# Moving VectorE's projection adds and inverse sums, and GpSimd's sines, within the quad of an attention loop

### Which function is being tuned?

```python
q = rms_norm(hidden_states @ q_a_w, q_a_ln_w) @ q_b_w          # 32 heads, 128 plain + 64 rotary
ckv = hidden_states @ kv_a_w
q_rot = apply_rope(q_rot, pos); k_rot = apply_rope(k_rot, pos)
scores = (q_pass . k_pass + q_rot . k_rot) * scale             # causal
p = jax.nn.softmax(scores, axis=-1)
out = (p @ v) @ o_w
...
x = x + attention(layernorm(x))
x = x + wkv(time_decay, time_first, layernorm(x), ctx_2048)
x = x + moe(layernorm(x))
```

### What was edited?

GpSimd, in its quad loop, does the sine of job `n + 5` before it scales the probabilities of quad `n`; before, it did so after. VectorE adds a projection half to `x` at the head of the quad after the one in which it did so, and takes the query parts of job `n + 6` before it inverts the sums of quad `n`. TensorE's, ScalarE's and the DMA queues' orders are as they were.

```diff
@@ GpSimd @@
             for n in range(NQ + 2):
                 c, k = n // BQ, n % BQ
+                if n + LEAD - 1 < NQ:
+                    take_sine(n + LEAD - 1)
                 if n < NQ:
                     scale_probs(n)
-                if n + LEAD - 1 < NQ:
-                    take_sine(n + LEAD - 1)
@@ VectorE @@
             for n in range(NQ + 2):
                 c, k = n // BQ, n % BQ
+                for m in range(KT):
+                    if (n - 1) % BC == Y_SLOTS[m] and BC < n <= NQ:
+                        add_outputs((n - 1) // BC - 1, m)
+                if n + LEAD < NQ:
+                    take_query(n + LEAD)
                 if n < NQ:
                     invert_sums(n)
-                if n + LEAD < NQ:
-                    take_query(n + LEAD)
                 if n + 1 < NQ:
                     negative_max(n + 1)
...
-                for m in range(KT):
-                    if k % BC == Y_SLOTS[m] and BC <= n < NQ:
-                        add_outputs(n // BC - 1, m)
                 for w, part in wave_parts(DVE_SLOTS, n):
                     dve_part(w, part)
```

### Where does the old version spend its time?

How to read it: one execution, slowest core, us unless ns; L and a number is a source line. 1 busy time by engine, 2 the same in 40 slices (tenths; PEclk the granted TensorE clock), 3 DMA queues, 4 the chain that set the end, 5 groups by cost and what they waited for, 6 DMA issues and landing times.

```text
span 1059.4 us, 17349 instructions
## 1 busy us (share of the span) xinstructions
PE 932.8 (88%) x5249; PEld 705.9 (67%) x5249; DVE 692.2 (65%) x1432; ACT 497.5 (47%) x1691; POOL 565.7 (53%) x537
## 2 busy tenths in 40 slices
PE   5999699999998988998987999898978879988992
PEld 3668567767666766776765667676746657768982
DVE  1155756666679779769779767878645685544543
ACT  1312255555554564554554556455446364335550
POOL 1102444555566586676567577667538854423441
PEclk9987799999998999998999999899898989999995
DMA  9994256665543344342432453342112212113327
GB/s 286 271 263 126 64 150 208 195 184 163 154 127 85 97 131 117 101 131 80 128 106 80 115 177 103 102 134 69 45 41 79 78 31 70 51 51 111 111 82 247
DMA packets 79353, 130.95 MB, mean 124 GB/s; under 512 B 10624, under 2 KB 47936, under 8 KB 79264
## 3 DMA queue, kind: packets, MB, share of 16 engines
q1 hardware_dynamic: 62800, 82.76, 28.0%
q0 software_dynamic: 16464, 47.10, 14.3%
HBM read 71.98 MB, written 41.06 MB: 107 GB/s over the span
## 4 chain that ended last, share of the span: by engine, by line
PE 42%; POOL 20%; issue 15%; DVE 14%; ACT 4%; DMA 4%; SPq 0%; POOLq 0%; DVEq 0%; ACTq 0%
PE ps L1424 38%; POOL qa L642 7%; POOL p L647 4%; DMA qs<-qt 3%; PE ps L1542 2%; DVE qt L859 2%; DVE nmax L865 2%; ACT p L1273 1%; DVE ps L1099 1%; POOL hs L692 1%; POOL wo L714 1%; POOL actl L743 1%; DVE qa L856 1%; POOL e2b L668 1%; PE ps L1833 1%
## 5 line engine op out<-in xcount | busy, mean ns | idle before, releaser
L647 POOL TENSOR_TENSOR p<-p,pinv 128x512 f32<-128x512 f32 x128 | 133.0, 1039 | 205.1 <-DVE pinv L872 204.8
L1273 ACT ACTIVATE p<-ps,nmax 128x128 f32<-128x128 f32 x512 | 180.8, 367 | 113.9 <-DVE nmax L865 111.7
L642 POOL TENSOR_TENSOR qa<-qa,qs 128x512 f32<-128x512 f32 x128 | 163.3, 1276 | 49.0 <-DMA qs<-qt 48.9
L1424 PEld LDWEIGHTS ps<-ka,qa 128*128 128x128 f32 x1024 | 139.8, 198 | 3.6
L1424 PE MATMUL ps<-ka,qa 128*128 128x128 f32 x1024 | 138.5, 280 | 0.0
L1287 ACT ACTIVATE oTh<-ps 128x256 fp32r<-128x256 f32 x128 | 49.1, 384 | 188.3 <-PE ps L1424 188.3
L1424 PE MATMUL ps<-qn1h,mw 128*128 128x512 f32 x256 | 115.5, 451 | 9.6 <-DVE mw L779 6.5
L856 DVE TENSOR_TENSOR qa<-ps,rope 128x512 f32<-128x512 f32 x128 | 87.3, 682 | 51.5 <-PE ps L1424 51.0
L1424 PE MATMUL ps<-pT,ckv 128*64 128x256 f32 x512 | 86.0, 415 | 30.4 <-ACT pT L1280 30.1
L1273 ACT ACTIVATION_READ_ACCUMULATOR p<-ps,nmax 128x1 f32 x512 | 105.0, 205 | 0.0
L1424 PE MATMUL ps<-oTh,wo 128*128 128x512 f32 x256 | 100.6, 434 | 1.7 <-DVE oTl L877 0.9
(11 more groups left out here) (233 smaller groups left out, 1971.1 us busy)
## 6 DMA issues: line engine op xcount, KB each, us to landing
mw<-mws POOLq DMA_DIRECT2D x24, 1024.0 KB, 5.6
hs<-hrow SPq DMA_DIRECT2D x64, 258.0 KB, 7.9
qs<-qt SPq DMA_DIRECT2D x256, 64.0 KB
wo<-wos POOLq DMA_DIRECT2D x24, 512.0 KB, 4.0
mws<-mw SPq DMA_DIRECT2D x8, 1024.0 KB, 8.1
raw_m<-in_head SPq DMA_DIRECT2D x8, 896.0 KB, 6.2
raw_v<-in_head SPq DMA_DIRECT2D x8, 640.0 KB, 6.2
rows<-hs SPq DMA_DIRECT2D x39, 129.0 KB, 2.1
```

What stands on the lines that cost most here:

```text
L642: pool.tensor_tensor(query, query, qs[:, job % 2, :], ALU.subtract).then_inc(q_set, 1)
L647: pool.tensor_tensor(p[:, n % 3, :, :], p[:, n % 3, :, :], pinv[:, n % 3, :].unsqueeze(2).to_broadcast([128, HG, S]), ALU.mult).then_inc(s ...
L1273: last = act.activation(p[:, n % 3, hd, :], bank(S_BANK + n % 2)[:, hd * S:hd * S + S], ACT.Exp, bias=nmax[:, n % 2, hd:hd + 1], accum_out ...
L1424: return pe.matmul(out, lhsT, rhs, start=start, stop=stop, **kw)
```

### How fast was the old version?

| | us |
|---|---|
| median of 3 runs (lowest, highest) | 1061.02 (1060.37, 1061.55) |
| the profiled execution's own time | 1061.23 |
| its span | 1059.4 |
| TensorE busy | 932.8 (88%) |
| VectorE busy | 692.2 (65%) |
| GpSimd busy | 565.7 (53%) |
| ScalarE busy | 497.5 (47%) |
| one query part on `qa` (VectorE), 128 times | 0.682 |
| one query part on `qt` (VectorE), 128 times | 0.694 |
| one scaling of probabilities (GpSimd), 128 times | 1.039 |
| one sine (GpSimd), 128 times | 1.276 |

### What happened to the run time?

Change in run time: +1.8%.

The changed kernel took 1079.90 us (1077.83 to 1082.48, 4 runs) beside 1060.69 us before: a ratio of 1.0182, 95% interval 1.0152 to 1.0212. It is 19 us slower. The profiled execution, the slowest of the four, has a span of 1080.7 us against 1059.4 us.

What follows compares the result with a forecast made beforehand. The prediction took the attention loop from 330 to 730 us as close to TensorE bound, with about 36 us idle. It summed 1061 - 6 - 1 + 3 = 1057 us, range 1046 to 1067.

Steps and rivals of the forecast that it cites:

- the inverse sums are 1.37 us later in VectorE's queue: VectorE's quad loop: inverse sums queue 1.37 us later; with late first adds and scaling's wait for sine rows, 3 us lost.
- The gain of 6 us from VectorE's waits: VectorE's waits before adds (19.8 us) and inverse sums (17.5 us) go; a sixth of these 37 us counts, 6 us.
- 1 us of gain: GpSimd does sines of 1.28 us inside its 132.8 us of waiting for inverse sums; perhaps 1 us for the path.
- The way to the other side, at 1067 us: At most of 24 group changes the transfer holds scaling, TensorE waits 0.3 us more; late first adds: 1067 us; slower 0.33.

### Why was the prediction wrong?

The prediction was 1057 us, 4 us faster, with a range of 1046 to 1067 us; the kernel took 1079.9 us, 19 us slower than before.

**The main cause is the place of the inverse sums in VectorE's queue, and the early sines hide most of what it costs.** Moved behind the query parts alone, with nothing else changed, the inverse sums made the kernel take 1116.0 us in place of 1058.8 us, 57 us more; with the late adds as well, 1119.8 us. The early sines then took 40 us of that back, to 1079.9 us. What is left, 19 us, is no longer due to one part alone. Put back in front of the query parts, the inverse sums give back about a third of it (1070.7 us, ratio 1.0123 and not 1.0182), the adds put back about a fifth (1076.9 us, 1.0143), and the intervals of both overlap that of the whole change. The sines alone took 1064.2 us (1.0043), and late adds alone measured nothing (1058.0 us), but the two together 1070.7 us. So the parts aren't terms of a sum, and why early sines and late adds cost 1.2% together stays open. The traces suggest one reason, which no run tests: with late adds alone, TensorE's wait for the adds grew by 5.5 us, but its waits for sines and for the inverse deviation shrank by 4.1 and 3.0 us; with early sines the wait for the adds grew by 10.3 us, and the wait for sines had gone already.

**The step that failed: "the inverse sums are 1.37 us later in VectorE's queue", priced with everything else that comes later at 3 us.** The lateness was too small, and the price far more so. The 1.37 us counted the two query parts and left out the wait in front of them: the first part needs queries that TensorE makes in the same quad. In the kernel before, VectorE inverted the sums first and then waited; changed, the inverse sums stand behind the wait. Against the start of those queries they came 2.5 us later in chunk 0 and 1.8 us later in chunks 1 to 3 (medians), and 3.0 us later in the one quad that was followed through. The waits view of the kernel before had that wait, 16.1 us from 330 to 860 us and 34.9 us from 130 to 320 us. It was not among the terms, because it ended in front of an operation that the change "only" moved up.

The price was worked out at the engine that does the work, and not at the end of the row that hangs on it. On GpSimd, scaling, sine, the next group's weights and the inverse deviation stand in one queue. With scaling in front, late inverse sums hold up all of it. With the inverse sums alone late, TensorE waited up to 3.5 us for the weights at the turn of a group in chunk 0 (6 waits, 16.7 us in all, where it had waited 6.5 us for VectorE's part of the same weights), 18.9 us for the inverse deviation (9.7 before), 14.3 us for sines (9.4 before) and 35.9 us for transposed probabilities (30.1 before). A run with only the wait for the queries put in front of the inverse sums, which came 1.0 us later by it in chunk 0 and at most 0.1 us later behind it, took 1063.6 us, so that much is nearly borne by slack. The two query parts without the wait were not run alone, so how the price of 57 us divides between parts and wait stays open.

**The clock was left out.** With the inverse sums alone late, TensorE stood idle for over 1.5 us at a stretch 24 times between 130 and 800 us, against 15 times before. Behind 20 of these stretches, against 8, the granted clock over the next 4 us was below 0.8: behind one of 2.49 us it was 0.60, where it had been 1.00, and a matmul took 0.63 us in place of 0.39 us. It didn't always fall; behind another stretch of 2.49 us it stayed at 1.00. The Trainium skill, "TensorE: Matmul & The Clock Gate", section "What's actually happening", puts it as a throttle that activity releases and that idle time brings back; these rows agree. In that kernel TensorE was busy 22.9 us longer for the same matmuls. In the whole change it was 10.8 us of a span 21.3 us longer, but that trace is of the slowest of four runs; with one small VectorE operation altered the kernel took the same time (1078.8 us), and TensorE was busy only 0.8 us longer than before. So the clock is a sure part of what late inverse sums cost alone, and an unsure one of the 19 us.

**The gain of 6 us from VectorE's waits did not come.** The waits did go: from 19.8 to 8.2 us before the adds, from 17.5 to 1.7 us before the inverse sums. Yet VectorE's wait before the query parts rose from 16.1 to 34.3 us in the same stretch, and from 51.0 to 100.6 us over the loop. A wait taken from one instruction of an engine that isn't the limit moved, for the most part, to the next one here. The late adds alone gave 0.9994 (0.9971 to 1.0017), no gain of their own.

**The sines: wrong in sign alone, and far too small inside the change.** The prediction gave them 1 us of gain. Alone they cost 0.4%: in the profiled run, a slow one of that kernel (1070.1 us), GpSimd waited 203.3 us for the sine's rows where it had waited 31.2 us, and now with the scaling behind it. VectorE's busy time rose by 14.3 us there, 8.7 us of it in one small operation with two SBUF inputs that waited for GpSimd. That extra VectorE time is not what the change costs: with one input of this operation read from PSUM (8.9 to 1.4 us) the changed kernel still took 1078.8 us. With the inverse sums late, though, early sines are worth 40 us, because sine and weights for the next group no longer stand behind a scaling that waits: TensorE's wait for sines fell from 21.1 to 0.5 us.

**The way to the other side, at 1067 us, was right in what it named and left out the largest part.** It had scaling wait for the sine's transfer, TensorE wait some 7 us more for probabilities, and the first add behind a wave part. All are in the trace: GpSimd's wait for the transfer rose from 11.5 to 48.1 us, TensorE's for probabilities from 29.4 to 36.5 us and its wait for the adds from 1.6 to 10.6 us. With just these two parts in, and the inverse sums left in front, the kernel took 1070.7 us, 1.2% slower; the part that cost most by itself was not in it.

### What carries over to other kernels?

Before moving an instruction behind another on an engine that works in program order, take the wait in front of that other from the waits view, see how much of it the moved instruction had already sat out, add the rest to the durations, and ask which engine's event now stands between the input and the result. Then follow the result down the next engine's queue to its last member, since everything behind the first consumer is late too. And test the parts of a change alone and in pairs: here one part alone cost 57 us, another saved 40 us of it, and neither could be told from the 19 us of the whole. And look at whether the profiled run is a typical one before a share of the loss is read from it.

### What did the runs show of the hardware?

A VectorE operation with two SBUF inputs that starts beside a GpSimd operation can wait through the GpSimd operation that follows as well, if that one comes without a gap: 2.09, 2.30 and 2.36 us for 16 columns that took 0.17 us at best, each time until 0.04 us behind the end of GpSimd's second operation. With the sines alone moved up it took up to 3.23 us, beside three GpSimd instructions in a row. The same operation with one input in PSUM took 0.17 us each of 8 times. The Trainium skill, "SBUF — State Buffer", section "SBUF: two separate sides", states an exclusive lock that is held for one whole instruction; the trace agrees that the small operation is blocked and not slowed, but here the block lasted through a second instruction of GpSimd, and the measurement decides.
